# Second attention of a two-layer block: banks and evacuations of the mixed scores, slot of the score tiles, order of the counts and moves

**Trace summary.** How to read it: one execution, slowest core, us unless ns; L and a number is a source line. 1 busy time by engine, 2 the same in 40 slices (tenths; PEclk the granted TensorE clock), 3 DMA queues, 4 the chain that set the end, 5 groups by cost and what they waited for, 6 DMA issues and landing times. The chain is left out here.

```text
span 2862.7 us, 55058 instructions
## 1 busy us (share of the span) xinstructions
PE 2122.9 (74%) x15932; PEld 1160.4 (41%) x15932; DVE 1972.3 (69%) x7867; ACT 1715.2 (60%) x3745; POOL 892.5 (31%) x3437
## 2 busy tenths in 40 slices
PE   1899968567777776776578998685677777777766
PEld 1333333234444444444443333423443544444455
DVE  4457722397988897879425774245988898888783
ACT  2257744236777787777332776262477787777761
POOL 1100000016766554535120000000466665544440
PEclk9879977656788998888786999595578888898878
DMA  2400011322333433442133000212223343334303
GB/s 75 99 1 0 1 32 30 102 65 74 102 102 106 117 111 107 115 112 53 50 107 80 1 0 3 58 69 63 70 84 101 105 115 114 111 111 116 101 5 108
DMA packets 182463, 212.89 MB, mean 74 GB/s; under 512 B 73568, under 2 KB 157680, under 8 KB 181232
## 3 DMA queue, kind: packets, MB, share of 16 engines
q1 hardware_dynamic: 182176, 209.55, 25.8%
HBM read 112.39 MB, written 96.99 MB: 73 GB/s over the span
## 5 line engine op out<-in xcount | busy, mean ns | idle before, releaser
L1538 PE MATMUL pc<-mix,ex 128*128 128x128 f32 (+2 forms) x2560 | 519.5, 342 | 419.7 <-ACT aT L1650 262.6
L1538 PEld LDWEIGHTS pc<-mix,ex 128*128 128x128 f32 (+2 forms) x2560 | 375.0, 216 | 674.3 <-ACT aT L1650 265.1
L1518 PE MATMUL pb<-dots,kron_pre 128*128 128x116 f32 (+40 forms) x784 | 380.2, 607 | 60.6 <-DMA dots<-dots_dram 53.2
L641 ACT ACTIVATE pt<-st 128x512 f32<-128x512 f32 x512 | 296.7, 601 | 194.3 <-PE st L566 188.2
L663 DVE TENSOR_REDUCE mx<-sm 128x1 f32<-128x1024 f32 x256 | 307.1, 1219 | 107.8 <-PE sm L551 97.8
L1613 ACT ACTIVATE junk<-xs,bound 128x212 bf16<-128x212 f32 (+44 forms) x416 | 336.5, 809 | 26.8 <-POOL bound L1413 26.0
L1650 ACT COPY aT<-pc 68x128 f32<-68x128 f32 (+4 forms) x704 | 233.1, 337 | 176.1 <-PE pc L1538 173.8
L1738 DVE TENSOR_SCALAR_CACHE_REDUCE wk<-xs,bound 128x212 f32<-128x212 f32 (+25 forms) x208 | 170.2, 856 | 138.8 <-POOL bound L1413 138.8
L1625 ACT ACTIVATE below<-xs,bound 128x212 bf16<-128x212 f32 (+25 forms) x208 | 168.3, 809 | 153.3 <-POOL bound L1413 145.4
L1775 DVE MAX8 seg<-wk 128x8 f32<-128x26 f32 (+61 forms) x1664 | 243.2, 222 | 0.0
L1518 PEld LDWEIGHTS pb<-dots,kron_pre 128*128 128x128 f32 x784 | 157.5, 244 | 165.2 <-DMA dots<-dots_dram 84.4
(11 more groups left out here) (283 smaller groups left out, 3639.2 us busy)
## 6 DMA issues: line engine op xcount, KB each, us to landing
qT_dram<-qT SPq DMA_DIRECT2D x2, 4096.0 KB
qg<-qT_dram SPq DMA_DIRECT2D x64, 128.0 KB, 5.4
at_dram<-ostage SPq DMA_DIRECT2D x32, 256.0 KB, 6.1
mixed_out<-at_dram SPq DMA_DIRECT2D x16, 512.0 KB, 7.2
qsp<-qk_parts SPq DMA_DIRECT2D x6, 768.0 KB
dots_dram<-dstage SPq DMA_DIRECT2D x16, 249.0 KB
dots_dram<-dstage SPq DMA_DIRECT2D x16, 241.0 KB
dots_dram<-dstage SPq DMA_DIRECT2D x16, 233.0 KB
```

Source lines behind the costliest of these rows:

```text
L641: nc.scalar.activation(pt[:, kt, :], st[:, kt % 2, :], ACT.Exp).then_inc(st_free, 1)
L1518: mm = nc.tensor.matmul(pb[:, n % 2, 0:c1 - c0], kron_pre[:].rearrange("p h i -> p (h i)"), dots[:, t % 3, c0:c1], start=True, stop=not end)
L1538: mm = nc.tensor.matmul(pc[0:rows, b, m * P:(m + 1) * P], ex[:, p % 2, j, first_of[kb]:first_of[kb] + rows], mix[:, j, :], start=True, sto ...
```

**Old kernel.**

| | us |
|---|---|
| median of 3 runs (lowest, highest) | 2845.92 (2843.32, 2859.07) |
| profiled execution, its own time | 2864.53 |
| its span | 2862.7 |
| busy in the span: PE, DVE, ACT, POOL | 2122.9 (74%), 1972.3 (69%), 1715.2 (60%), 892.5 (31%) |
| mean granted TensorE clock | 0.816 of full speed |

**Reference program.**

```python
q = l2norm(q); k = l2norm(k)                              # k, v: 4 memory keys, then 1024
dots = jnp.einsum('bhid,bhjd->bhij', q, k) * QK_SCALE
dots = jnp.einsum('hg,bgij->bhij', W_pre_th, dots)        # mixed over the heads
dots = jnp.where(causal[None, None], mask_value, dots)
top = jax.lax.top_k(dots, TOPK)[0]                        # TOPK = 64
vk = top[..., -1:]
dots = jnp.where(dots < vk, mask_value, dots)
attn = jax.nn.softmax(dots, axis=-1)
attn = jnp.einsum('hg,bgij->bhij', W_post_th, attn)
out = jnp.einsum('bhij,bhjd->bhid', attn, v)
```

**Patch.** The mixed scores get four PSUM banks, two for each unit of the pair, and the score tiles one slot of two banks in place of two. Up to 1024 keys a unit is mixed at once and evacuated by one instruction that reads both banks; the last pair, 1028 keys wide, takes two. The next pair's first unit is mixed in the middle of TensorE's round. ScalarE does its counts after the second move ahead of the last counts. GpSimd does the second move first and `finish` last, and the fourth move leaves out the step that adapts the slope (`grow`) and uses a fixed factor.

```diff
...
             PICK1 = 24
             SHORTER, LONGER = 0.6, 1.3
             GROW = LONGER - SHORTER
+            LAST = 0.8
             BEND0, FLOOR0 = 0.45, 0.5
             BEND1, FLOOR1 = 0.45, 0.55
             SLACK = 3.0
...
 
                 return sum(2 * len(keys_of(e)) for e in range(g)) + half * len(keys_of(g)) + k
 
+            def lots(p):
+
+                c = cuts(wide(p))
+                return [c] if len(c) < 3 else [c[:1], c[1:]]
+
             def mixes_to(t):
 
-                return sum(len(cuts(wide(e // 2))) for e in range(t))
+                return sum(len(lots(e // 2)) for e in range(t))
 
             def copies_to(t):
 
...
                 sc = sb("sc", [P, 2], ctx=ctx)
                 rec = sb("rec1", [P, 2], ctx=ctx)
                 mix = sb("mix", [P, 2, P], ctx=ctx)
-                pa = ps("pa2", [P, 2, 2, 512], ctx)
-                pb = ps("pb2", [P, 2, 512], ctx)
+                pa = ps("pa2", [P, 2, 512], ctx)
+                pb = ps("pb2", [P, 2, 2, 512], ctx)
                 pc = ps("pc2", [P, 2, 512], ctx)
                 (slot0, slot1, q_in0, q_in1, in0, in1, in2, qk_ready, staged, mixed, xs_ready, sampled, start_ready,
                  moved0, moved1, moved2, moved3, seen0, seen1, seen2, seen3, seen4, left_ready, pool_step, ex_ready, ex_zero, step,
...
                             g, u = t // 4, t % 4
                             for n in range(tiles_to(g + 1, 0, 0) - 2, tiles_to(g + 1, 0, 0)):
                                 sp.wait_ge(slot_saved[n % 2], 32 * (n // 2 + 1))
-                            at_least(sp, mixed, mixes_to(2 * ((t - 3) // 2) + 2) - 1 + (t - 3) % 2 if t >= 3 else 0)
+                            at_least(sp, mixed, mixes_to(t - 2) if t >= 3 else 0)
                             sp.dma_start(dots[:, t % 3, 0:wide(t // 2)],
                                          dots_dram[g, :, u * IL:(u + 1) * IL, 0:wide(t // 2)]
                                          ).then_inc(dots_in[t % 3], 16)
...
                                 return
                             q = p % 4
                             pool.wait_ge(sampled, p + 1)
-                            highest = rm[:, q, len(cuts(wide(p))) - 1]
+                            highest = rm[:, q, len(lots(p)) - 1]
                             ins = nc.gpsimd.tensor_scalar(nmax[:, q], highest, -1.0, None, ALU.mult)
                             if p in SOUGHT:
                                 link(nc.gpsimd.tensor_tensor(slope[:, q], highest, sample[:, q, :, 7], ALU.subtract))
...
                             if p not in SOUGHT:
                                 return
                             q, w = p % 4, wide(p)
-                            unit = GROW * GROW * TARGET / BEND1
+                            unit = LAST * GROW * TARGET / BEND1
                             pool.wait_ge(seen3, sought(p) + 2)
                             link(nc.gpsimd.tensor_scalar(off[:, q, 1], signs[:, q], 2 * TARGET - w, 0.5 * unit,
                                                          ALU.add, ALU.mult))
-                            nc.gpsimd.tensor_scalar(tmp[:, 3], off[:, q, 1], SLACK * unit, -SLACK * unit, ALU.min, ALU.max)
-                            grow(q, 1)
+                            link(nc.gpsimd.tensor_scalar(tmp[:, 3], off[:, q, 1], SLACK * unit, -SLACK * unit,
+                                                         ALU.min, ALU.max))
                             link(nc.gpsimd.tensor_tensor(tmp[:, 3], off[:, q, 1], tmp[:, 3], ALU.subtract))
                             shift(p, 3, tmp[:, 3], bound[:, q])
 
...
 
                         nc.gpsimd.memset(ex[:], 0.0).then_inc(ex_zero, 1)
                         for i in range(-3, PR):
+                            move1(i + 2)
                             move3(i + 1)
-                            move1(i + 2)
                             start(i + 3)
-                            finish(i + 1)
                             move2(i + 2)
                             move0(i + 3)
+                            finish(i + 1)
 
                     @block.tensor
                     def _(pe):
...
                             c0, c1 = keys_of(g)[k]
                             if half == 0 and k == 0:
                                 pe.wait_ge(q_in[g % 2], 16 * (g // 2 + 1))
-                            at_least(pe, staged, n - 1)
+                            at_least(pe, staged, n)
                             for cg in range(4):
                                 for a in range(2):
                                     r = 4 * half + cg
-                                    mm = nc.tensor.matmul(pa[32 * cg:32 * cg + 32, n % 2, a, 0:c1 - c0],
+                                    mm = nc.tensor.matmul(pa[32 * cg:32 * cg + 32, a, 0:c1 - c0],
                                                           qg[a * DH1:(a + 1) * DH1, g % 2, r, :],
                                                           kT[a * DH1:(a + 1) * DH1, r, c0:c1], start=True, stop=True)
                             mm.then_inc(qk_ready, 1)
 
-                        def blend(p, some):
+                        def blend(p, j, e=0):
 
                             if not 0 <= p < PR:
                                 return
-                            todo = [(j, c) for c in cuts(wide(p)) for j in range(2)]
-                            for m, (j, (c0, c1)) in enumerate(todo):
-                                if m not in some:
-                                    continue
-                                t = 2 * p + j
-                                n = mixes_to(2 * p) + m
-                                if c0 == 0:
-                                    pe.wait_ge(dots_in[t % 3], 16 * (t // 3 + 1))
-                                at_least(pe, xs_ready, n - 1)
-                                end = c1 == wide(p)
-                                mm = nc.tensor.matmul(pb[:, n % 2, 0:c1 - c0], kron_pre[:].rearrange("p h i -> p (h i)"),
-                                                      dots[:, t % 3, c0:c1], start=True, stop=not end)
-                                if end:
-                                    mm = nc.tensor.matmul(pb[:, n % 2, c1 - c0 - 2 * IL:c1 - c0], identb[:],
-                                                          hide[:, (1 - j) * IL:(3 - j) * IL], start=False, stop=True)
+                            t = 2 * p + j
+                            if e == 0:
+                                pe.wait_ge(dots_in[t % 3], 16 * (t // 3 + 1))
+                                at_least(pe, xs_ready, mixes_to(t - 1) if t >= 2 else 0)
+                            else:
+                                pe.wait_ge(xs_ready, mixes_to(t) + e)
+                            for lot in lots(p)[e:e + 1]:
+                                for k, (c0, c1) in enumerate(lot):
+                                    end = c1 == wide(p)
+                                    mm = nc.tensor.matmul(pb[:, j, k, 0:c1 - c0], kron_pre[:].rearrange("p h i -> p (h i)"),
+                                                          dots[:, t % 3, c0:c1], start=True, stop=not end)
+                                    if end:
+                                        mm = nc.tensor.matmul(pb[:, j, k, c1 - c0 - 2 * IL:c1 - c0], identb[:],
+                                                              hide[:, (1 - j) * IL:(3 - j) * IL], start=False, stop=True)
                                 mm.then_inc(mixed, 1)
 
                         def back(p, j, first, end):
...
                             for half in range(2):
                                 for k in range(len(keys_of(g))):
                                     scores(g, half, k)
-                        blend(0, (0, 1))
+                        for j in range(2):
+                            blend(0, j)
                         for i in range(-3, PR + 1):
                             tiles = tiles_at(i)
                             back(i - 1, 0, 0, 1)
-                            blend(i + 3, (2, 3))
+                            if i + 3 == PR - 1:
+                                blend(i + 3, 0, 1)
                             back(i - 1, 0, 1, 2)
                             for tile in tiles[:1]:
                                 scores(*tile)
                             back(i - 1, 0, 2, 4)
-                            blend(i + 3, (4, 5))
+                            if i + 3 == PR - 1:
+                                blend(i + 3, 1, 1)
                             back(i - 1, 1, 0, 1)
+                            blend(i + 4, 0)
                             for tile in tiles[1:2]:
                                 scores(*tile)
                             back(i - 1, 1, 1, 4)
                             for tile in tiles[2:]:
                                 scores(*tile)
-                            blend(i + 4, (0, 1))
+                            blend(i + 4, 1)
                             if i > 0 and i % PS == 0:
```

(60 more changed lines are left out.)

**After the run.** Slower: a run takes 4.9% more time than it did.

The changed kernel took 2988.85 us, the median of 4 runs (2975.86 to 3007.40), against 2851.78 us for the kernel before: a ratio of 1.0491, with a 95% interval of 1.0441 to 1.0541. It is slower by 137 us. The profiled execution took 3007.4 us, its span is 3005.6 us, and the mean granted TensorE clock was 0.792 of full speed.

A forecast was written before the change was run, and what follows sets the result against it. The prediction took a cycle of VectorE and ScalarE, with GpSimd's small steps between, to bound each round over row pairs. 2845.9 - 30 - 13 - 10 gave about 2793 us, shaded to 2810, range 2755 to 2870.

The forecast's parts named there:

- the stall's term in the sum for the wide rounds: Mid-round mixing of the first unit: scores late from DRAM stall every second round 3 to 5 us; 40 us were charged.
- The gain set against the stall: Wide rounds: reordering counts and moves gives 50 us, less 40 us for the stall, so 10 us off.
- The strongest way to slower: Stall of 5 us in some 34 even rounds, 170 us; reordering returns only 110; 2905 us; slower in all 0.23.
- The reordering: ScalarE's counts and GpSimd's moves: VectorE waits less for the bound, 30 us off narrow rounds, 50 us in wide ones.
- The evacuations: Widths over 512: one evacuation a unit replaces two, 0.2 us by 132 units, 26 us, half showing: 13 us.
- The single slot: One slot for score tiles costs about nothing, since the tile before was copied out.

**Why the prediction was wrong.**

The forecast was 2810 us, between 2755 and 2870, with a chance of 0.60 for faster. The measured time is 2988.85 us, slower by 4.9%.

**The main cause.** The change mixes the first unit of the next pair in the middle of TensorE's round, before its scores are back from DRAM. TensorE's waits for that DMA rose from 53.2 to 235.1 us, ScalarE's waits for the transposes behind it from 173.8 to 411.7 us. With this one call moved to the end of the round and all else of the change kept, the kernel took 2808.18 us, 181 us less. With the call left in mid-round but the scores made a group earlier and read a round earlier, it took 2777.26 us. So it is not the place alone but the place together with late scores; each of the two cures it.

**The step that failed** is the stall's term in the sum for the wide rounds. The forecast did name the stall, 3 to 5 us in every second round, from a trace in which 13.9 us passed between staging and mixing and the mixing already waited for the DMA at its later place. By these figures some 34 such rounds lose 102 to 170 us; the sum had 40 us, without a reason for the difference, against 50 us of gain, so 10 us in favour. Measured, the wide rounds of both batches, from pair 24 on, lost 184 us: 171 us in the 40 rounds with the stall, 4.3 us each, and 13 us in the others.

- The stall passes on in full. In one such round 13.2 us passed from the staged tile (1232.36) to the mixing (1245.59), so the forecast had the trip right. TensorE had idled 5.83 us, ScalarE idled 7.75 us for the transposes behind the mixing and a score tile, and VectorE's next round began 4.58 us late. Over the whole span, too, the time followed TensorE's waits for the scores: with the tiles a group earlier these waits were 58 us less and the time 47 us less, with the late mixing 182 and 181 us, with early tiles and early reads 212 and 212 us.
- What the clock adds is not separated. In that round TensorE was at half clock (0.50), so that mixing took 3.42 us and not the 1.70 us it takes at full clock. But the clock had fallen before the wait for the scores, after 3.79 us of idling for a copy, and with early scores a mid-round mixing that waited for nothing still took 2.78 us, in a kernel that lost no time. No run changes the clock alone.
- The gain set against the stall was too large. With the reordering alone the wide rounds took 30 us less, not 50. In the changed kernel 131.9 us of ScalarE's waiting for a bound stand before the counts with the second bound, where the kernel before had 145.4 us before the last counts; but with the late mixing they are 133.2 us, so they are no part of the loss.

**The strongest way to slower** in the forecast was this mechanism, 170 us of stalls in 34 rounds, less 110 us given back by the reordering, for 2905 us, and it got part of a chance of 0.23. The stalls were about that large (171 us). Of the 110 us the loops gave back only 19, in the narrow rounds.

**The reordering** was put at 30 us in the narrow rounds and 50 us in the wide ones. With the reordering alone the kernel took 2776.62 us, a ratio of 0.9735, some 75 us less. That is near the 80 us, but in part by luck: in the loops of the two batches only 38 us of it show (1446.9 to 1409.0 us), 8 in the narrow rounds and 30 in the wide ones. The rest lies outside the counted rounds, mostly in stages that the edit does not touch, where the two profiled executions differ by their granted clock. All four executions with the reordering alone (2767.70 to 2781.89 us) lie below all of the kernel before, so this rest is not one execution's chance; what brings it is not shown. The narrow rounds gained 19 us with the whole change.

**The evacuations** were put at 26 us of VectorE's work and 13 us of time. VectorE's busy time fell from 1972.3 to 1949.8 us, by 22.5 us, but no gain is seen in the time: with everything changed and the late mixing the kernel took 2808.18 us, 32 us more than with the reordering alone and the old banks, evacuations and slots; 11 us of this lie in the loops (1420.1 against 1409.0 us). Which part costs this was not tried.

**The single slot** for score tiles was put at about nothing. ScalarE's wait for those tiles hardly moved, from 83.3 to 85.5 us, but TensorE now waits for the slot: 10.1 us in the changed kernel and 27.7 us with the late mixing. No run changes the slot alone, so its price is open.

**What to carry to other kernels.**

Before moving work earlier in an in-order engine's round, trace its input back to the event that starts it and add the trip around the loop: an input that arrives just in time at the old place can be late by the distance of the move, and all that the engine does afterwards waits with it. If the input is a trip through DRAM, look also at what stands in front of its read in the queue of the engine that issues it; producing the data earlier gave 47 us, and issuing the read earlier as well gave 212 us. When a forecast names a stall, multiply it by its rounds and put that product into the sum: here it was 102 to 170 us and stood there as 40. When a change has several parts, price each by itself: the new order of counts and moves alone took 2776.62 us where the whole change took 2988.85.

**What the runs showed of the hardware.**

The granted clock of TensorE in stages whose instructions are the same in both kernels differs between profiled executions. In the stretch from 100 to 200 us it was 0.66 in the kernel before and 0.86 in the kernel with the reordering alone (length in us, busy us and instructions of PE, PEld, DVE, ACT and POOL, granted clock, DMA share, GB/s; the kernel before first):

```profile
100.00:200.00 100.00, 89.23 (x343) 32.53 (x342) 53.59 (x67) 34.96 (x60) 1.07 (x4) 0.66 0.23 53
```

```profile
100.00:200.00 100.00, 87.48 (x446) 33.94 (x444) 66.80 (x86) 47.47 (x83) 1.58 (x6) 0.86 0.22 53
```

TensorE is busy for about as long in both, 89.23 and 87.48 us, and 343 and 446 matmuls are recorded. This need not come from the edit: the kernel before with its score tiles made a group earlier, the same program in this stretch, was granted 0.85 here. Pair 12 of the first batch was counted at 627.3 us in the kernel before and at 606.6 us with the reordering alone: 20 us that arise ahead of everything that the reordering touches. Differences of 10 or 20 us between single profiles of this kernel are to be read in the stage where they are claimed.
